# First cross-attention of a two-layer Perceiver, ordered by column blocks of keys and unrolled, with two pairs of heads scored in row halves

### What is the reference?

```python
# x: (8, 64, 512) latents, ctx: (8, 1601, 512), 16 heads of 32
q = layernorm(x) @ W_q.T * 32 ** -0.5
k, v = ctx @ W_k.T, ctx @ W_v.T
for h in range(16):
    s = q[h] @ k[h].T + slope[h] * ((key_pos - query_pos) + where(mask == 0, -1e30, 0))
    p = exp(s - max(s))
    out[h] = (p @ v[h]) / (1 + sum(p))
x = x + out @ W_o.T
```

### Which lines change?

The loop over batch elements is unrolled in every engine. Keys are projected by output block (128 rows, that is two pairs of heads) and, within it, by four column blocks; the scores of a column block are made for both pairs of the output block as soon as its keys are there, as matmuls of 64 rows in the upper and the lower half of the array, alternating. Transposes and weighing stand between projection tiles. The next element's context is split by column blocks, and its first key block is projected at the end of the present element. Projections have a ring of three PSUM banks of their own, the weighed heads the eighth bank, two pairs at a time. All biases are made on GpSimd, as a product of two tensors with the slope broadcast; before, they were a scaling by a per-partition scalar, on two engines. The copies that split an element's latents into halves stand ahead of the value tiles instead of ahead of the keys, and the last value tile is one group of 512 columns instead of four of 128.

```diff
...
-        a_Qbd_all = ar.take(PAIRS * P)
-        a_Qbd = hi_lo(a_Qbd_all, PAIRS)
+        a_Qbd_all = ar.take(C * P)
+        a_Qbd = hi_lo(a_Qbd_all, C)
         a_QT = ar.take(C * N, C)
...
+        ringA = Ring([4, 5, 6], sem("proj_bank_filled"), sem("proj_bank_emptied"))
+        heads_filled, heads_emptied, attn_made = sem("heads_filled"), sem("heads_emptied"), sem("attn_made")
+        low_made = sem("low_made")
...
+                def k_tile(b, o, j):
+                    lo, hi = CHUNKS[j]
+                    if o == 0:
+                        pe.wait_ge(ctx_split, 4 * b + j + 1 if b else 4)
+                    group(ringA, lambda k: ps[:, k, 0:hi - lo],
                           [m for c in range(C) for m in three(cut(a_wk, c, P * o, P * (o + 1)), cut(a_ctx, c, lo, hi))])
+                    keys_at[o, j] = fillsA.n
                 def v_tile(i):
-                    group(ringS, lambda k: ps[:, k, :],
-                          [m for c in range(C) for m in three(cut(a_ctx, c, P * i, P * (i + 1)), cut(a_wv, c, 0, D))])
-                def v_last():
-                    for q in range(4):
-                        group(ringV, lambda k: ps[0:LAST, k, 0:P],
-                              [m for c in range(C)
-                               for m in three(cut(a_ctx, c, S2 - LAST, S2), cut(a_wv, c, P * q, P * (q + 1)))])
-                def scores(p, j):
+                    n = min(P, S2 - P * i)
+                    group(ringA, lambda k: ps[0:n, k, :],
+                          [m for c in range(C) for m in three(cut(a_ctx, c, P * i, P * i + n), cut(a_wv, c, 0, D))])
+                def scores(b, o, j):
                     lo, hi = CHUNKS[j]
-                    return group(ringV, lambda k: ps[:, k, 0:hi - lo],
-                                 three([h[:, p, :] for h in a_Qbd], cut(a_KT, p // 2, lo, hi)))
+                    if (o, j) == (0, 0):
+                        pe.wait_ge(qbd_made, 8 * (b + 1))
+                    pe.wait_ge(ringA.emptied, keys_at[o, j])
+                    k = fillsV.n
+                    if k >= 3:
+                        pe.wait_ge(ringV.emptied, k - 2)
+                    banks = [ringV.banks[(k + r) % 4] for r in range(2)]
+                    for m, (q, kt) in enumerate(three(a_Qbd, a_KT)):
+                        for r in range(2):
+                            rows_of = slice(S * r, S * (r + 1))
+                            mm = nc.tensor.matmul(ps[:, banks[r], 0:hi - lo], q[rows_of, o, :], kt[rows_of, o, lo:hi],
+                                                  start=(m == 0), stop=(m == 2))
+                            if m == 2:
+                                ringV.fill(mm)
...
-                        ring = (ringS, ringV)[g % 2]
+                        ring = (ringA, ringV)[g % 2]
...
+                def values(b):
+                    for i in range(KT_TILES):
                         v_tile(i)
+                        if 4 <= i < 8:
+                            scores(b, 0, i - 4)
+                        if i in (9, 10):
+                            turn_probs(b, i - 9)
+                def first_keys(b):
+                    for j in range(4):
+                        k_tile(b, 1, j)
+                        if j < 2:
+                            if j == 0:
+                                pe.wait_ge(ringA.emptied, fillsA.n - 1)
+                            weigh_values(b, j)
+                        else:
+                            scores(b, 1, j - 2)
+                    scores(b, 1, 2)
+                def keys(b, o):
+                    k_tile(b, o, 0)
+                    scores(b, o - 1, 3)
+                    k_tile(b, o, 1)
+                    k_tile(b, o, 2)
+                    turn_probs(b, 2 * o - 2)
+                    k_tile(b, o, 3)
+                    turn_probs(b, 2 * o - 1)
+                    scores(b, o, 0)
+                    weigh_values(b, 2 * o - 2)
+                    scores(b, o, 1)
+                    weigh_values(b, 2 * o - 1)
+                    scores(b, o, 2)
+                def next_keys(b):
+                    k_tile(b + 1, 0, 0)
+                    scores(b, 3, 3)
+                    k_tile(b + 1, 0, 1)
+                    k_tile(b + 1, 0, 2)
+                    turn_probs(b, 6)
+                    turn_probs(b, 7)
+                    weigh_values(b, 6)
+                    k_tile(b + 1, 0, 3)
+                    weigh_values(b, 7)
+                all_emptied(ringS)
+                for j in range(4):
+                    k_tile(0, 0, j)
+                for b in range(B):
+                    values(b)
+                    first_keys(b)
+                    keys(b, 2)
+                    keys(b, 3)
+                    if b < B - 1:
+                        next_keys(b)
+                scores(B - 1, 3, 3)
                 pe.drain().then_inc(kt_free, 1)
+                turn_probs(B - 1, 6)
+                turn_probs(B - 1, 7)
+                weigh_values(B - 1, 6)
+                weigh_values(B - 1, 7)
+                pe.wait_ge(attn_made, 8 * B)
...
+                def ctx_upper(b, j):
+                    lo, hi = CHUNKS[j]
+                    act.wait_ge(stage_in[j % 2], 32 * (b - 1) + 16 * (j // 2 + 1))
+                    nc.scalar.activation(a_ctx[0][:, :, lo:hi],
+                                         a_stage[j % 2][:, 0:C * (hi - lo)].rearrange("p (c n) -> p c n", c=C),
+                                         ACT.Copy).then_inc(ctx_hi, 1)
...
+                def bias(b, p):
+                    if 8 * b + p >= 2:
+                        pool.wait_ge(row_max, b * PAIRS + p - 1)
+                    nc.gpsimd.tensor_tensor(a_bias[:, p % 2, :], a_dist, col("slopes")[:, p:p + 1].broadcast_to([P, S2]),
+                                            ALU.mult).then_inc(bias_made[p % 2], 1)
+                def ctx_lower(b, j):
+                    lo, hi = CHUNKS[j]
+                    pool.wait_ge(ctx_hi, b * 4 + (j + 1))
+                    nc.gpsimd.tensor_tensor(a_ctx[1][:, :, lo:hi],
+                                            a_stage[j % 2][:, 0:C * (hi - lo)].rearrange("p (c n) -> p c n", c=C),
+                                            a_ctx[0][:, :, lo:hi], ALU.subtract).then_inc(ctx_split, 1)
                 distances(0)
+                for p in range(2):
+                    bias(0, p)
+                for b in range(B):
+                    for p in range(2, 6):
+                        bias(b, p)
+                    if b < B - 1:
+                        ctx_lower(b + 1, 0)
+                    for p in (6, 7):
+                        bias(b, p)
+                    if b < B - 1:
+                        for j in (1, 2, 3):
+                            ctx_lower(b + 1, j)
+                        distances(b + 1)
+                        for p in range(2):
+                            bias(b + 1, p)
...
+                def heads_out(b, o):
+                    rd = a_rd[:, 2 * o:2 * o + 2]
+                    dve.wait_ge(heads_filled, 4 * b + o + 1)
+                    link(V.tensor_scalar(rd, a_rs[:, 2 * o:2 * o + 2], 1.0, P_UP, ALU.add, ALU.mult))
+                    chain.done(V.reciprocal(rd, rd))
+                    both = ps[:, HEADS_BANK, 0:2 * P].rearrange("p (r k n) -> p r k n", r=2, k=2)
+                    V.tensor_copy(a_low, both[:, :, 1, :]).then_inc(low_made, 1)
+                    dve.wait_ge(low_made, 4 * b + o + 1)
+                    V.tensor_tensor(a_low, a_low, both[:, :, 0, :], ALU.add).then_inc(heads_emptied, 1)
+                    dve.wait_ge(heads_emptied, 4 * b + o + 1)
+                    chain.wait()
+                    out = a_attn[:, b, 2 * P * o // 2:2 * P * (o + 1) // 2].rearrange("p (r h n) -> p r h n", r=2, h=2)
                     for h, rows_of in enumerate((slice(0, S), slice(S, P))):
+                        V.tensor_tensor(out[:, :, h, :], a_low[rows_of, :, HD * h:HD * (h + 1)],
+                                        rd[rows_of].rearrange("p (r n) -> p r n", n=1).broadcast_to([S, 2, HD]),
+                                        ALU.mult).then_inc(attn_made, 1)
+                def latents(b):
...
+                        dst = [h[HD * r:HD * (r + 1), :, S * (r % 2):S * (r % 2 + 1)] for h in a_Qbd]
+                        blocks.append((dst, a_QT[HD * r:HD * (r + 1), :, S * b:S * (b + 1)]))
...
+                def values(b):
+                    latents(b)
+                    for i in range(KT_TILES):
+                        v_tile(i)
+                        if i == 0 and b:
+                            heads_out(b - 1, 3)
+                        if 4 <= i < 8:
+                            add_bias(b, 0, i - 4)
+                        if i in (9, 10):
+                            turn_probs(i - 9)
+                def first_keys(b):
+                    k_tile(1, 0)
+                    k_tile(1, 1)
+                    k_tile(1, 2)
+                    add_bias(b, 1, 0)
```

(187 more changed lines are left out.)

119 lines of the change are left out of this document (50 added, 69 removed).

### What did one profiled run look like?

One profiled execution on the slowest core, in us unless ns is written; L12 is line 12 of the kernel. 1 busy time (PEld: TensorE's weight loads), 2 busy tenths in 40 slices (PEclk: granted clock), 3 DMA queues, 4 the chain that ended last, 5 costly groups with the idle time before them and its releaser, 6 DMA issues.

```text
span 2659.3 us, 36213 instructions
## 1 busy us (share of the span) xinstructions
PE 2287.7 (86%) x13196; PEld 1346.3 (51%) x13196; DVE 1603.5 (60%) x2954; ACT 924.6 (35%) x1517; POOL 370.4 (14%) x124
## 2 busy tenths in 40 slices
PE   6999999999899967897998997998877766667998
PEld 3565565655556542345775775443432222235776
DVE  6456464655737579334444445033287999975877
ACT  2445363553636432201553454101124322211222
POOL 2143351533415100000000000000011000000000
PEclk8999999999999988896998999999985688877999
DMA  4021020201201030103664565369400000004563
GB/s 178 4 73 53 24 76 2 75 27 51 76 2 51 1 158 0 63 0 147 253 248 178 222 253 221 120 218 361 156 6 0 0 0 0 0 3 188 195 223 121
DMA packets 54221, 267.87 MB, mean 101 GB/s; under 512 B 5248, under 2 KB 21888, under 8 KB 40752
## 3 DMA queue, kind: packets, MB, share of 16 engines
q1 hardware_dynamic: 54064, 265.76, 27.5%
HBM read 264.70 MB, written 1.05 MB: 100 GB/s over the span
## 4 chain that ended last, share of the span: by engine, by line
PE 63%; DVE 17%; issue 13%; ACT 4%; DMA 2%; SPq 1%; DVEq 0%; POOL 0%; ACTq 0%; POOLq 0%
PE ps L377 37%; PE ps L635 10%; PE ps L623 3%; DVE arena L2056 2%; PE ps L643 2%; PE ps L453 2%; PE ps L662 2%; DMA arena<-in_ctxT 1%; PE ps L781 1%; DVE wbuf L1448 1%; PE ps L815 1%; ACT arena L991 1%; PE ps L388 1%; DVE arena L2068 1%; ACT arena L999 1%
## 5 line engine op out<-in xcount | busy, mean ns | idle before, releaser
L377 PE MATMUL ps<-wbuf,arena 128*128 128x512 f16 (+4 forms) x2464 | 497.2, 356 | 28.6 <-DVE hn L1492 24.2
L377 PE MATMUL ps<-arena,wbuf 128*128 128x400 f16 (+2 forms) x1920 | 441.9, 390 | 27.4 <-issue 13.5
L377 PEld LDWEIGHTS ps<-wbuf,arena 128*128 128x128 f16 (+2 forms) x2464 | 230.2, 106 | 278.4 <-issue 41.5
L377 PEld LDWEIGHTS ps<-arena,wbuf 128*128 128x128 f16 (+1 forms) x1920 | 223.0, 117 | 234.6 <-issue 110.6
L635 PE MATMUL ps<-arena,wbuf 128*128 128x128 f32 x2368 | 277.6, 279 | 20.4 <-issue 20.4
L635 PEld LDWEIGHTS ps<-arena,wbuf 128*128 128x128 f32 x2368 | 270.9, 194 | 41.7 <-issue 41.7
L1448 DVE SCALAR_TENSOR_TENSOR arena<-ps,arena 128x512 f16<-128x512 f32 (+1 forms) x256 | 142.2, 586 | 214.2 <-ACT arena L962 213.1
L908 PE MATMUL ps<-arena,cols 128*128 128x512 f32 x256 | 159.5, 781 | 99.3 <-DVE arena L2056 99.3
L1448 DVE SCALAR_TENSOR_TENSOR wbuf<-ps,wbuf 128x400 f16<-128x400 f32 (+3 forms) x256 | 138.2, 578 | 139.0 <-ACT wbuf L962 137.9
L962 ACT ACTIVATE arena<-ps 128x512 f16<-128x512 f32 (+1 forms) x256 | 122.2, 516 | 246.9 <-PE ps L377 207.9
L1304 POOL TENSOR_SCALAR arena<-arena,cols 128x1601 f32<-128x1601 f32 x32 | 138.8, 4337 | 495.1 <-DVE small L1481 493.0
(11 more groups left out here) (288 smaller groups left out, 3190.5 us busy)
## 6 DMA issues: line engine op xcount, KB each, us to landing
wbuf<-in_wC SPq DMA_DIRECT2D x22, 2052.0 KB, 7.3
wbuf<-in_wC SPq DMA_DIRECT2D x22, 2048.0 KB, 7.3
wbuf<-in_wF SPq DMA_DIRECT2D x15, 2048.0 KB, 7.7
wbuf<-in_ctx SPq DMA_DIRECT2D x48, 512.0 KB, 9.1
wbuf<-in_ctxT SPq DMA_DIRECT2D x28, 800.5 KB, 4.4
arena<-in_ctxT SPq DMA_DIRECT2D x24, 800.0 KB, 11.6
wbuf<-in_wF SPq DMA_DIRECT2D x15, 1024.0 KB, 4.9
wbuf<-in_wB SPq DMA_DIRECT2D x12, 1024.0 KB, 9.2
```

Source lines behind the costliest of these rows:

```text
L377: mm = nc.tensor.matmul(out(bank), a, b, start=(k == 0), stop=(k == len(pairs) - 1))
```

### How fast was the old version?

| | |
|---|---|
| median of three runs | 2667.54 us |
| profiled execution, its own time | 2661.11 us |
| its span (first to last instruction) | 2659.3 us |
| mean granted TensorE clock | 0.92 of full speed |
| TensorE busy over the span | 2287.7 us, 86% |
| VectorE | 1603.5 us, 60% |
| ScalarE | 924.6 us, 35% |
| GpSimd | 370.4 us, 14% |

### Faster or slower?

Slower: a run takes 5.9% more time than it did.

The kernel became slower: 2819.97 us (2816.26 to 2822.15) against 2666.32 us for the kernel before on the same chip, a ratio of 1.0588 with a 95% interval of 1.0562 to 1.0613. The span of the profiled execution grew from 2659.3 to 2814.1 us, and the granted clock of TensorE fell from 0.92 to 0.894.

A forecast was written before the change was run, and what follows sets the result against it. The prediction took TensorE to bound the first cross-attention. 8 times (14 gained minus 7 of new waits) plus 11.7 us once, for key tiles no longer waiting for VectorE, made about 68 us, so 2598 us, range 2535 to 2660.

The forecast's parts named there:

- TensorE sets the time: First cross-attention: TensorE is the engine rarely idle, and one batch element costs it about 113 us.
- the row halves overlap: Scores: two pairs in row halves overlap on the array, saving 8.2 of about 16.5 us an element.
- The gain of 14 us an element: First cross-attention: overlapping scores, no loop edge and no waits for VectorE's output heads together save TensorE 14 us an element.
- the loop edge: Between elements: TensorE issues nothing for 3.03 us ahead of a transpose; unrolling removes this.
- its waits for VectorE's heads: Scores wait for VectorE's output heads, 0.53 us in about six pairs; some 3 us an element goes.
- the term of 7 us an element for new waits: First cross-attention: held latents' copies and a late column block or two cost 7 us an element, half the gain.
- four copies that would hold VectorE by 15 us: Latents' split before the first value tile: slow beside GpSimd, perhaps 15 us, of which about 7 us are slack.
- the late column blocks: One or two late column blocks, counted within the estimated 7 us of new waits an element.
- The forecast of a slower kernel: Row halves do not overlap and GpSimd's chain holds every element by 15 us: about 2728 us; chance of slower 0.15.
- GpSimd's chain of biases, distances and low halves: In the slower case, GpSimd's work on these holds every element of the first cross-attention by 15 us.

### Why was the prediction wrong?

The main cause of the outcome is that VectorE stands still behind GpSimd. The change put instructions of VectorE with their data in SBUF alone (copies of the latents, scalings of two columns and products that finish the heads) in places where GpSimd is at work. While they waited no bank of PSUM was emptied, TensorE stood idle, and its clock fell. With VectorE's instructions untouched and GpSimd's distances and biases cut to 8 columns, the kernel took 2661.72 us instead of 2819.97: the whole loss of 154 us was gone.

1. **That TensorE sets the time, with 113 us an element before the change, held.** The period was 113.3 us before and 134.8 us after, and against the repaired kernel TensorE's idle time and its slower matmuls make up the whole difference (point 7).

2. **That the row halves overlap held, not quite in full.** Six half-height matmuls took 0.69 us in the new order, against 1.1 us for six of full height. The Trainium skill, page TensorEngine Tiling (Array Packing), section Key Properties, says that different tiles of the array can execute in parallel; this trace agrees, with those 0.69 us. Sixteen such groups make about 6.6 us an element, an estimate from these two durations, where the forecast had half of 16.5 us, 8.2.

3. **The gain of 14 us an element was nearly there, hidden by waits.** It was to come from the row halves, from the 3 us that TensorE idled at the loop edge, and from some 3 us of its waits for VectorE's heads. In the kernel with three repairs (latents split earlier, heads in their old form, next context split earlier) an element took 105.5 us, 7.8 less than before the change. The two old waits, 2.9 and 3.1 us an element, were gone. TensorE was busy for 6.3 us an element less, with a granted clock of 1.00 against 0.98, so a part of that is clock. Together that is about 12 us. Against it stood new waits of 5.1 us an element: 2.3 for exponentials, 1.5 before scores and 1.3 elsewhere, these last two for VectorE. This kernel took 2608.17 us, 58 us less than the kernel before. That the forecast, 14 less 7 an element and 68 us in all (which makes 2599.5 us and not 2598), comes near those 58 us is chance: its 7 us stood for VectorE's holds and a late context, which in this kernel are repaired, and not for the waits that are left.

4. **The step that failed is the term of 7 us an element for new waits.** What the repairs gave back measured 29.3 us: 134.8 us an element with the change as it was, 105.5 us with all three. Splitting the latents when GpSimd is idle gave 62 us of the kernel's time; finishing the heads with one factor from PSUM gave 80 us; both gave 164 us; moving two column blocks of the next context ahead on top of both gave 47 us.

5. **The latents were foreseen and priced about right, then averaged away.** The forecast named four copies that would hold VectorE by 15 us, of which 7 us are slack. The four took 13.75 us and TensorE was idle for 7.88 us behind them. By the forecast's own numbers 15 less 7 is already 8 us, and the late column blocks (2.5 and 3.9 us in one element) come on top; the sum took 7 us for all of it.

6. **The heads were not looked at.** The forecast asked which old instruction would move beside GpSimd, and not which new one the change writes. The new form of the heads multiplies an SBUF tensor by an SBUF tensor and scales two columns in SBUF. These are tiny, and each that started while GpSimd was at work stood still until GpSimd's instruction ended: 4.94 us for two products that take 0.47 us when GpSimd is idle. The old form took one factor from PSUM and one column at a time, 0.249 and 0.149 us, and was never held.

7. **No price was put on the clock.** Behind an idle stretch of 7.88 us, 24 value matmuls took 7.47 us where the same 24 take 5.35 us at the full clock. Over six elements TensorE's idle time was 26.6 us an element with the change as it was and 5.3 us with the three repairs, and its 4536 matmuls took 108.2 and 100.2 us an element, with granted clocks of 0.91 and 1.00. So of the 29.3 us, 21.3 were idle time and 8.0 slower matmuls. That the clock makes these 8.0 us is read from the granted clock; no run changed the clock alone.

8. **The forecast of a slower kernel rested mostly on another mechanism.** It wanted row halves that do not overlap, and GpSimd's chain of biases, distances and low halves holding every element by 15 us, 2728 us in all. The halves overlapped, and VectorE waited for no bias in the trace. Of the chain only the low halves of the context held TensorE, by 6.4 us an element. The time was 2820 us.

The rule behind points 5 and 6 stands in the Trainium skill, page SBUF — State Buffer, section Who interferes with whom. It says that VectorE and GpSimd share a pair of ports under an exclusive lock, which VectorE needs for copies, casts and scalings that run with both ports, and for instructions with two inputs in SBUF, the latter against a GpSimd instruction that reads SBUF. This trace agrees: casts, scalings of two columns and products of two SBUF tensors ended within 0.2 us of GpSimd's instruction, and the copy out of PSUM beside them kept its 0.27 us. The Trainium skill, page VectorE: DVE Perf Modes, section What auto-detection actually checks, adds that both ports serve one instruction where a single source and the destination lie in SBUF and their outermost dimensions above one are both even or equal. This trace agrees as far as it goes: a scaling of 128x2 took up to 3.0 us, and one of 128x1, in the kernel with the old form of the heads, at most 0.155 us. By these rules it could have been read from the diff which instructions would be held, though not what that would cost.

### What carries over to other kernels?

When work moves, look at what the two engines that share ports do at the same moment, and at every instruction that the change writes, however small: a scaling of 128x2 cost 3 us here because a pass of 1601 columns was running on GpSimd. Three ways out were measured here: one factor of the product in PSUM and one column at a time (80 us), the instructions moved to a stretch in which GpSimd is idle (62 us), and GpSimd's long passes cut short, which here left their work out (158 us). An idle stretch of TensorE can cost more than its length: behind one of 7.88 us, 24 matmuls took 7.47 us instead of 5.35.

### What was not expected of the hardware?

GpSimd paid nothing. Its mask pass took 5.63 us with VectorE waiting behind it, and the same 5.63 us with the latents and the heads both repaired, where no instruction of VectorE waited behind it; VectorE bore the whole wait. VectorE did not wait for GpSimd to run out of work either: in 13.75 us four copies were done while GpSimd ran its mask pass, a sum and two biases, four instructions back to back with less than 0.1 us between them. One copy ended within 0.16 us after each of the four.

Repairing the latents alone gave 62 us and the heads alone 80 us, both together 164 us. A part of the extra 22 us is in the trace: with the latents alone moved away, the last heads of each element met GpSimd in their place, the products of the heads took 119.7 us instead of 85.5, and TensorE's value tiles still waited 19.4 us for VectorE, against 7.2 us with both repairs. The rest was not traced; the granted clock of the whole execution rose from 0.894 to 0.904 and 0.901 with one repair, and to 0.912 with both.
